# Seams of a four-layer graph network: sums, scores, normalisations, loads and moments in other places, and plain fp32 scores for the first graph of each attention layer

## What was changed

The loads of layers 1 and 2 are issued one step earlier or ahead of a store; for this each load waits for its own two buffers alone. ScalarE's and VectorE's first steps of a new layer take other places among the last of the old one (`EVICTIONS_OPENED_AFTER`, `SUMS_OPENED_AFTER`). The first graph of layers 1 and 3 takes its scores from `q_sb` and `k_sb` in plain fp32, on TensorE at the end of step -1, with no split by GpSimd; `q_sb` becomes double. The last graph of layers 1 and 3 has its own `y` (in `recip_t`), moments and rstd, its last product with v and the transposes of the reciprocals stand ahead of the projection of the graph before, and VectorE's last steps are ordered by `last_graphs`. Of the last graphs of layers 0 and 2, one is normalised by ScalarE after it has copied q of the next layer, and the other by GpSimd. Several fillers become fewer.

```diff
 OPENED_AFTER = {(0, B - 1): [-2], (0, B): [-1], (1, B - 1): [-2], (1, B): [-1], (2, B - 1): [-2], (2, B): [-1]}
 ALL_STORED_BEFORE = [0, 1, 2, 1]
-TRANSFERS_OPENED_AFTER = {**OPENED_AFTER, (2, B): [], (2, B + 1): [-1]}
+EVICTIONS_OPENED_AFTER = {**OPENED_AFTER, (1, B - 1): [], (1, B): [-2, -1]}
+SUMS_OPENED_AFTER = {(0, B - 1): [-2], (0, B + 1): [-1], (1, B): [-2], (1, B + 1): [-1], (2, B): [-2], (2, B + 1): [-1]}
+TRANSFERS_OPENED_AFTER = {(0, B - 2): [-2], (0, B): [-1], (1, B - 1): [-2, -1], (2, B - 1): [-2], (2, B + 1): [-1]}
...
@@ -383,6 +387,11 @@
             def load(self, sp, g):
+                for n in range(2):
+                    if self.L > 0 and g.is_number(n):
+                        sp.wait_ge(layers[self.L - 1].s["xt_ps"], B - 1 + n)
+                        if self.L - 1 != 2:
+                            sp.wait_ge(layers[self.L - 1].s["residual_ready"], B - 1 + n)
                 wait(sp, self.s["xt_ps"], g.count(1, -1))
                 if self.L != 2:
                     wait(sp, self.s["residual_ready"], g.count(1, -1))
...
             def y(self, g):
-                return y_pair[:, g.par] if self.L in (0, 2) else y_sb
+                if self.L in (0, 2):
+                    return y_pair[:, g.par]
+                return recip_t if g.is_number(B - 1) else y_sb
+
+            def is_apart(self, g):
+
+                return self.L in (1, 3) and g.is_number(B - 1)
+
+            def moments(self, g):
+
+                return (last_mean_var, last_rstd) if self.is_apart(g) else (mean_var, rstd)
             def dve_stats(self, dve, g):
                 dve.wait_ge(self.s["y_summed"], g.count(1, 1))
+                if self.is_apart(g):
+                    dve.wait_ge(self.s["y_var"], g.count())
                 for nt in range(NT):
...
                 last.then_inc(self.s["y_stats"], 1)
                 dve.wait_ge(self.s["y_stats"], g.count(1, 1))
-                wait(dve, self.s["rstd_ready"], g.count())
+                if not self.is_apart(g):
+                    wait(dve, self.s["rstd_ready"], g.count())
                 if self.L in (0, 2):
                     wait(dve, self.s["shift_ready"], g.count())
                 part(dve)
                 for nt in range(NT):
-                    last = nc.vector.bn_aggr(mean_var[:, nt, :], stats[:, nt, :])
+                    last = nc.vector.bn_aggr(self.moments(g)[0][:, nt, :], stats[:, nt, :])
                 last.then_inc(self.s["y_var"], 1)
             def pool_rstd(self, pool, g):
                 pool.wait_ge(self.s["y_var"], g.count(1, 1))
+                if self.is_apart(g):
+                    pool.wait_ge(self.s["rstd_ready"], g.count())
                 part(pool)
-                nc.gpsimd.tensor_scalar(var_eps[:], mean_var[:, :, 1], EPS, 1.0, ALU.add, ALU.mult
+                nc.gpsimd.tensor_scalar(var_eps[:], self.moments(g)[0][:, :, 1], EPS, 1.0, ALU.add, ALU.mult
                                         ).then_inc(self.s["var_eps_ready"], 1)
                 pool.wait_ge(self.s["var_eps_ready"], g.count(1, 1))
-                wait(pool, self.s["out_ready"], g.count())
-                nc.gpsimd.tensor_tensor(rstd[:], var_eps[:], minus_half[:], ALU.pow
+                if not self.is_apart(g):
+                    wait(pool, self.s["out_ready"], g.count())
+                nc.gpsimd.tensor_tensor(self.moments(g)[1][:], var_eps[:], minus_half[:], ALU.pow
                                         ).then_inc(self.s["rstd_ready"], 1)
             def pool_normalize(self, pool, g):
...
+                    if g.is_number(B + 1):
+                        self.pool_normalize(pool, g + -2)
                 return step
             def tensor(self, pe):
...
-                    if g.has(-3):
+                    if g.has(-3) and not g.is_number(B + 1) and not g.is_number(B + 2):
                         self.act_normalize(act, g + -3)
                     if g.has(0):
...
+                    if g.has(-2) and not g.is_number(B + 1):
                         self.dve_stats(dve, g + -2)
                     if g.has(0):
...
+                                            whole.rearrange("p t n -> p (t n)"), 1.0, 1.0, ALU.mult, ALU.mult
                                             ).then_inc(S["qk_parts"], 1)
-                    pool.wait_ge(S["qk_parts"], g.count(4, 2 * n + 1))
+                    pool.wait_ge(S["qk_parts"], g.count(4, 2 * n - 3))
                     part(pool)
                     nc.gpsimd.tensor_tensor(parts[LOW][:].rearrange("p t n -> p (t n)"),
-                                            whole[:].rearrange("p t n -> p (t n)"),
+                                            whole.rearrange("p t n -> p (t n)"),
                                             parts[HIGH][:].bitcast(F32).rearrange("p t n -> p (t n)"),
                                             ALU.subtract).then_inc(S["qk_parts"], 1)
...
-                    if g.has(1):
-                        split(g + 1, 0, q_sb, q_parts)
-                        split(g + 1, 1, k_sb, k_parts)
+                    if g.has(1) and not g.is_number(-1):
+                        split(g + 1, 0, q_sb[:, 1 - g.par], q_parts)
+                        split(g + 1, 1, k_sb[:], k_parts)
                     if g.has(-1) and not g.is_number(B):
                         o_low(g + -1)
-                    if g.has(-2) and not g.is_number(B + 1):
+                    if g.has(-2) and (self.L == 1 or not g.is_number(B) and not g.is_number(B + 1)):
                         self.pool_normalize(pool, g + -2)
                 return step
...
                         pe.wait_ge(layers[self.L - 1].s["y_summed"], B)
-                    if ot == 0:
-                        pe.wait_ge(S["qk_parts"], g.count(4, 4))
+                    if ot == 0 and g.is_number(0):
+                        pe.wait_ge(S["q_ready"], 1)
+                        pe.wait_ge(S["k_ready"], 1)
+                    elif ot == 0:
+                        pe.wait_ge(S["qk_parts"], g.count(4))
                     wait(pe, S["max_ready"], g.count(H, ot * HG))
+                    if g.is_number(0):
+                        for qt in range(NT):
+                            for a in range(HG):
+                                head = slice(a * DH, (a + 1) * DH)
+                                last = nc.tensor.matmul(ps[:, BANK_S + a, qt * N:(qt + 1) * N],
+                                                        q_sb[head, 0, ot, qt * P:(qt + 1) * P],
+                                                        k_sb[head, ot, :], start=True, stop=True)
+                        last.then_inc(S["scores_ps"], 1)
+                        return
                     for qt in range(NT):
                         for i, (b, c) in enumerate(((HIGH, HIGH), (HIGH, LOW), (LOW, HIGH))):
                             for a in range(HG):
...
                 def step(g):
-                    now, after, before = g.has(0), g.has(1), g.has(-1)
+                    now, after, before = g.has(0), g.has(1), g.has(-1) and not g.is_number(B)
+                    if g.is_number(-1):
+                        for name in (["mi_scaled"] if self.L == 1 else ["wh_ready", "e_src_ready"]):
+                            pe.wait_ge(layers[self.L - 1].s[name], B)
                     if g.is_number(0):
                         if self.L == 3:
                             pe.wait_ge(layers[2].s["max_ready"], B)
-                        busy(16, BANK_O)
-                        scores(g, 0)
+                        busy(8, BANK_O)
                     if after:
                         q(g + 1)
-                    if g.is_number(0):
-                        busy(14, BANK_O)
                     if now:
                         transpose_probs(g, 0)
                     if g.is_number(0):
-                        busy(7, BANK_O)
+                        busy(5, BANK_O)
                     if before:
                         pv(g + -1, 1)
                     if now:
@@ -870,6 +908,8 @@
                         transpose_probs(g, 4)
                         pv(g, 0)
                         transpose_probs(g, 5)
+                    if g.is_number(-1):
+                        scores(g + 1, 0)
                     if g.has(2):
                         if after:
                             pe.wait_ge(S["v_ready"], g.count(1, 2))
@@ -880,9 +920,11 @@
                         transpose_probs(g, 6)
                     if g.is_number(B - 1):
                         transpose_probs(g, 7)
+                        pv(g, 1)
+                        transpose_recip(g)
                     if g.is_number(B):
-                        busy(20, BANK_PT)
-                    if before:
+                        busy(9 if self.L == 1 else 14, BANK_PT)
+                    if g.has(-1):
                         project_out(g + -1, 0)
                         project_out(g + -1, 1)
                     if now and not g.is_number(B - 1):
...
```

(82 more changed lines are left out.)

## What the kernel has to compute

```python
def _layernorm(x, axis=-1, eps=1e-05):
    m = jnp.mean(x, axis=axis, keepdims=True)
    v = jnp.var(x, axis=axis, keepdims=True)
    return (x - m) / jnp.sqrt(v + eps)
...
    # layer 0
    out = deg[None, :, None] * (mi + b) + jnp.einsum('ij,bjo->bio', a, mj)
...
    # layers 1 and 3
    q = split_heads(h @ Wq.T + bq)
    k = split_heads(h @ Wk.T + bk)
    v = split_heads(h @ Wv.T + bv)
    scores = jnp.einsum('bhqd,bhkd->bhqk', q, k) * scale
    scores = jnp.where(mask, -jnp.inf, scores)
    attn = jax.nn.softmax(scores, axis=-1)
    out = jnp.einsum('bhqk,bhkd->bhqd', attn, v)
    out = out.transpose(0, 2, 1, 3).reshape(b, n, D_MODEL)
    return out @ Wo.T + bo
...
    # layer 2
    logits = e_src[:, :, None] + e_dst[:, None, :]
    logits = jnp.where(logits >= 0, logits, NEG_SLOPE * logits)
    logits = jnp.where(mask, -jnp.inf, logits)
    attn = jax.nn.softmax(logits, axis=-1)
    out = jnp.einsum('bnm,bmd->bnd', attn, Wh)
...
    x = _layernorm(x + _L0_gnn_ref(x, adj, L0_gnn_W, L0_gnn_b), axis=-1)
    x = _layernorm(x + _L1_gnn_ref(x, adj, ...), axis=-1)
    x = _layernorm(x + _L2_gnn_ref(x, adj, ...), axis=-1)
    x = _layernorm(x + _L3_gnn_ref(x, adj, ...), axis=-1)
```

## Where the time went without the edit

| what | value |
|---|---|
| time, median of 3 runs | 1330.05 us (1329.84 to 1331.29) |
| time of the profiled execution, its span | 1329.33 us, 1327.1 us |
| busy: PE, DVE, ACT, POOL | 1286.9, 1046.4, 1059.9, 824.6 us |
| chain that ended last: PE, DVE, issue, ACT, POOL, DMA | 83%, 8%, 4%, 2%, 1%, 1% |
| layer 0, from 27 to 158 us: PE busy | 130.44 of 131.00 us |
| seam 0 to 1, 158 to 200: PE, DVE, ACT, POOL busy | 38.67, 26.71, 23.33, 20.79 of 42.00 us |
| layer 1, 200 to 636: PE busy | 434.75 of 436.00 us |
| seam 1 to 2, 636 to 690: PE, DVE, ACT, POOL busy | 46.53, 38.25, 35.56, 20.06 of 54.00 us |
| layer 2, 690 to 818: PE, DVE busy | 124.95, 117.07 of 128.00 us |
| seam 2 to 3, 818 to 868: PE, DVE, ACT, POOL busy | 45.33, 32.34, 33.95, 21.51 of 50.00 us |
| layer 3, 868 to 1292: PE busy | 424.00 of 424.00 us |
| end, 1292 to 1327: PE, DVE, ACT, POOL busy | 24.17, 22.19, 19.70, 18.54 of 35.00 us |
| granted clock of PE | 1.00 in each stretch, 0.98 in the last |
| one step of layer 0 on the chain | 4.62 us |
| split scores of four heads on the chain (L763, 24 matmuls) | 0.94 us |

### One profiled run, no edit

How to read it: one execution, slowest core, us unless ns; L and a number is a source line. 1 busy time by engine, 2 the same in 40 slices (tenths; PEclk the granted TensorE clock), 3 DMA queues, 4 the chain that set the end, 5 groups by cost and what they waited for, 6 DMA issues and landing times.

```text
span 1327.1 us, 42751 instructions
## 1 busy us (share of the span) xinstructions
PE 1286.9 (97%) x13008; PEld 1105.6 (83%) x13008; DVE 1046.4 (79%) x3847; ACT 1059.9 (80%) x3187; POOL 824.6 (62%) x1162
## 2 busy tenths in 40 slices
PE   7999989999999999999899999899999999999996
PEld 6888888888888888888689888788888888888885
DVE  5788867887878787878678998578788878787886
ACT  3444459989898999899768787689998898889985
POOL 3455645777777777777523333467777777777775
PEclk9999999999999999999999999999999999999999
DMA  5233310110100011000022222100011001100100
GB/s 151 97 115 117 103 73 24 40 37 32 40 36 35 32 40 39 32 32 34 33 97 103 103 101 89 49 34 34 34 40 40 32 32 40 40 32 32 40 26 33
DMA packets 50749, 71.90 MB, mean 54 GB/s; under 512 B 6000, under 2 KB 26096, under 8 KB 50672
## 3 DMA queue, kind: packets, MB, share of 16 engines
q1 hardware_dynamic: 50672, 70.93, 15.0%
HBM read 12.20 MB, written 8.39 MB: 16 GB/s over the span
## 4 chain that ended last, share of the span: by engine, by line
PE 83%; DVE 8%; issue 4%; ACT 2%; POOL 1%; DMA 1%; DVEq 1%; SPq 0%; POOLq 0%; ACTq 0%
PE ps L245 38%; PE ps L783 19%; PE ps L800 9%; PE ps L763 9%; PE ps L413 3%; PE ps L819 2%; PE ps L1166 2%; DVE stats L444 1%; DVE probs L1248 1%; DVE probs_t L1259 1%; DVE probs_t L1305 1%; ACT probs L918 1%; DMA x_in<-x_res 1%; DMA x_res<-in_L_gnn_Wo 0%; DVE mean_var L452 0%
## 5 line engine op out<-in xcount | busy, mean ns | idle before, releaser
L918 ACT ACTIVATE probs<-probs,neg_max 128x256 f32<-128x256 f32 x1024 | 510.2, 502 | 48.1 <-DVE neg_max L998 45.2
L998 DVE CUSTOM_DVE_ANT_0 probs<-ps,mask 128x256 f32<-128x256 f32 x1024 | 385.1, 419 | 156.8 <-PE ps L763 155.6
L783 PE MATMUL ps<-ident,probs 128*128 128x128 f32 x2048 | 322.4, 280 | 9.3 <-ACT probs L918 4.9
L783 PEld LDWEIGHTS ps<-ident,probs 128*128 128x128 f32 x2048 | 224.3, 140 | 82.0 <-DVE probs_t L1008 36.2
L459 POOL TENSOR_SCALAR var_eps<-mean_var 128x2 f32<-128x2 f32 x128 | 24.7, 193 | 277.0 <-DVE mean_var L452 277.0
L918 ACT ACTIVATION_READ_ACCUMULATOR probs<-probs,neg_max 128x1 f32 x1024 | 195.5, 191 | 0.0
L1008 DVE COPY probs_t<-ps 128x512 f32<-128x512 f32 x256 | 176.4, 689 | 23.1 <-PE ps L783 22.8
L928 ACT ACTIVATE probs_t<-ps 128x512 f32<-128x512 f32 x256 | 150.8, 589 | 35.1 <-PE ps L783 35.1
L471 POOL TENSOR_SCALAR y_out<-y_sb,mean_var,rstd 128x256 f32<-128x256 f32 x124 | 151.8, 1228 | 0.5 <-POOL rstd L463 0.5
L800 PE MATMUL ps<-probs_t,v_sb 128*32 128x256 f32 x2048 | 137.0, 385 | 1.3 <-ACT probs_t L928 1.3
L675 POOL TENSOR_SCALAR recip_rep<-recip,defined 128x256 f32<-128x256 f32 x128 | 59.7, 477 | 110.9 <-DVE recip L1013 110.9
(11 more groups left out here) (193 smaller groups left out, 3833.0 us busy)
## 6 DMA issues: line engine op xcount, KB each, us to landing
x_res<-y_out SPq DMA_DIRECT2D x96, 256.0 KB, 2.3
x_in<-x_res SPq DMA_DIRECT2D x96, 256.0 KB, 2.3
x_in<-in_x SPq DMA_DIRECT2D x32, 256.0 KB, 2.8
out_y<-y_out SPq DMA_DIRECT2D x32, 256.0 KB, 2.1
x_res<-in_L_gnn_W SPq DMA_DIRECT2D x3, 256.0 KB, 4.6
x_res<-in_L_gnn_Wq SPq DMA_DIRECT2D x2, 256.0 KB, 4.7
x_res<-in_L_gnn_Wk SPq DMA_DIRECT2D x2, 256.0 KB, 5.0
x_res<-in_L_gnn_Wv SPq DMA_DIRECT2D x2, 256.0 KB, 5.2
```

The lines of the kernel that those rows point to most:

```text
L783: last = nc.tensor.transpose(ps[:, bank, kt * N + qt * P:kt * N + (qt + 1) * P], probs[:, h, qt, kt * P:(kt + 1) * P], ident[:])
L918: last = nc.scalar.activation(probs[:, h, qt, :], probs[:, h, qt, :], ACT.Exp, bias=neg_max[:, g.par, j:j + 1], scale=-1.0, accum_out=sums ...
L998: last = nc.vector.tensor_tensor_reduce(probs[:, h, qt, :], ps[:, BANK_S + h % HG, qt * N:(qt + 1) * N], mask[:, qt, :], -SCALE, HIGHEST, ...
```

## Timing with the edit

Faster: a run takes 0.69% less time than it did.

The changed kernel takes 1320.80 us (median of 4 runs, 1319.88 to 1322.44) beside 1329.94 us before: a ratio of 0.9931, 95% interval 0.9913 to 0.9948, 9.1 us less. The forecast was 1312 us.

A forecast was written before the change was run, and what follows sets the result against it. TensorE was taken as fully busy inside the attention layers (424.00 of 424.00 us), leaving only three seams and the end: 8.5, 3, 5 and 1.5 us sum to 18 of 1330, giving 1312 us, range 1305 to 1321.

The forecast's parts named there:

- VectorE would become the new wait: At the seams: VectorE, taking on moved moments and sums, becomes the new wait and leaves a gain of 8 to 10 us.
- Seam 0 to 1: Layer 0 to 1: earlier load, no splits or normalisation before the exponentials, which start at about 179, not 187.74: 8.5 us saved.
- Seam 1 to 2: Layer 1 to 2: last store, with graph 3's load behind it, some 3 us sooner as o's last normalisation goes ahead.
- its rival, the clock: Around the seams: fewer filler transposes let TensorE's clock fall to half speed, about 1348 us; slower given 0.04.
- Seam 2 to 3: Layer 2 to 3: scores right behind v and one maximum start the exponentials near 840.7, not 845.86: 5 us saved.
- The end: End of kernel: last product with v no longer stands behind the 1.41 us projection of the graph before: 1.5 us saved.
- Plain fp32 scores: First graph's scores: plain fp32 costs about what three split passes do, 1.00 us (fp32 product with v) against 0.94.

## Afterwards

### Why the prediction was half right

The change made the kernel 9.1 us faster (1329.94 to 1320.80 us, 0.9931). The main cause is that the first graph of the two attention layers gets its scores and exponentials earlier, which brought the scores of the next graph forward by 4.9 us in layer 1 and by 5.3 us in layer 3; with the splits on GpSimd put back in front of the first scores, and all else as changed, 6.6 of the 9.1 us were gone (1327.39 us). What kept the gain from the forecast 18 us is above all the seam from layer 1 to layer 2, 5.7 us worse than forecast, where a load queued behind a store left TensorE idle and then at half clock; the seam from layer 0 to 1 gave 3.6 us less than forecast, and the end 1.0 us less.

That the time lies in the range of 1305 to 1321 us, at its edge, is in part luck. The prediction had also said that 8 to 10 us might be left because VectorE would become the new wait. The size came out, the reason did not: the chain at the seam that lost time runs over GpSimd, a store and a load, and the clock.

**Seam 0 to 1, forecast 8.5 us less, measured 4.9** (the exponentials start 5.2 us sooner, at 182.52 instead of 187.74). The prediction said that GpSimd's four splits held the first scores, and that the first load of layer 1 held the seam by a whole step of 4.62 us. The first holds: with the splits put back alone, and all else as changed, the first scores came 4.5 us later again and the whole kernel took 1327.39 us, 6.6 us more (a stretch at a granted clock of 0.71 included). The second was the step that failed. It followed the next layer's x from about 169.6 us, but until 172.9 TensorE still had layer 0's last products to do, and even with the early load the transposes start at 173.85. In the trace before it waited only 0.91 us for this load,

```profile
173.80 0.63 PE L413 MATMUL ps<-ident,x_in 128*128 128x128 f32 x4 [0.91 <-DMA x_in<-x_res]
```

and with the two loads put back to their old place the kernel took 1321.71 us, 0.9 us more, not 4.6. The chain of waits led through the load, but what a link of the chain is worth is only its lead over the next thing that would have ended last.

**Seam 1 to 2, forecast 3 us less, measured 2.7 more.** The prediction expected the last store of layer 1, and the load of graph 3 of layer 2 behind it, some 3 us sooner. Measured from the last scores of layer 1 the load starts at 25.60 us after (667.83 less 642.23) and at 25.35 us before (671.91 less 646.56). Some 1.6 us of this are a fall of the clock that came in this execution ahead of the store: in the runs with the splits back and with the first loads of layer 1 back, which had no such fall there, the load starts at 24.0 us (670.99 less 646.97, 667.51 less 643.47). So the step gave 1.3 us at best, not 3. The last normalisation of o did go ahead, but on the chain the last two normalisations of y now stand one behind the other on GpSimd, 2.3 and 2.4 us; before, the last one was VectorE's, in 0.73 us. No run put this back alone.

```profile
670.61 0.73 DVE L1035 TENSOR_SCALAR y_out<-y_sb,mean_var,rstd 128x256 f32<-128x256 f32 x2 [1.38 <-POOL rstd L463]
```

Meanwhile TensorE's work ahead of the load, with 25 fillers fewer in it, did get earlier, so its wait grew from 0.2 us to 4.63 us, and the wait brought a second cost that the prediction had named only as its rival, the clock: in the 5 us from 671 on, the granted clock was 0.53, half speed, where the same work had run at full clock before. That cost 2.4 us, nearly all of the 2.7. Both were shown by one run each. With the load alone moved ahead of the two stores, both went, and the kernel took 1313.11 us, 7.7 us less (6.5 to 7.2 us by the traces without the early fall of the clock); the stretch from the last scores of layer 1 to the weighted sum of graph 30 in layer 2 is then 5.7 us shorter than before (174.47 against 180.21), so the seam had more to give than the 3 us forecast. With the load left and the idle time filled with 34 transposes, only the clock's part went, and it took 1318.82 us, 2.0 us less. The Trainium skill (TensorE: Matmul & The Clock Gate, "What's actually happening") names two levels of the array's clock, 1.2 GHz idle and 2.4 GHz busy; the trace agrees that there are two, with a granted clock of 0.53 in the 5 us from 671 on and of 1.00 there with the idle time filled, and the same 18 matmuls in 3.86 us and in 2.14 us, a factor of 1.8.

**Seam 2 to 3, forecast 5 us less, measured 5.3.** Right in size, and only partly by the mechanism given. With the splits back this seam lost 1.9 of the 5.3 us. The other 3.5 us are by subtraction all else that was changed here; the new places of layer 2's last sum, moments and normalisation are the likely part, but were not run alone. The trace before shows them on the chain: VectorE took the sum and the moments (L1305 and those behind it) ahead of the first maximum (L998),

```profile
840.91 0.87 DVE L1305 SCALAR_TENSOR_TENSOR probs_t<-ps,src_recip,x_res 128x256 f32<-128x256 f32 x2
841.81 0.75 DVE L444 BATCH_NORM_STATS2 stats<-probs_t 128x6 f32<-128x256 f32 x2
842.75 0.25 DVE L452 BATCH_NORM_AGGREGATE mean_var<-stats 128x2 f32<-128x6 f32 x2 [0.19 <-DVE stats L444]
843.01 0.42 DVE L998 CUSTOM_DVE_ANT_0 probs<-ps,mask 128x256 f32<-128x256 f32 x1
```

and ScalarE a normalisation ahead of the first exponentials:

```profile
844.77 1.09 ACT L490 ACTIVATE y_out<-probs_t,shift,rstd 128x256 f32<-128x256 f32 x2 [3.52 <-POOL shift L482]
```

**The end, forecast 1.5 us less, measured 0.5.** The last product with v no longer stands behind the projection of 1.41 us, but it now waits for ScalarE's eviction of the last transposed probabilities, 0.78 us of idle time on TensorE, which that projection had covered:

```profile
1306.46 1.07 PE L840 MATMUL ps<-probs_t,v_sb 128*32 128x256 f32 x16 [0.78 <-ACT probs_t L970]
```

**Plain fp32 scores** were forecast to cost what three split passes do: 1.08 us for the 16 matmuls after, 0.94 us for the 24 before.

What stays open: how the 3.5 us of seam 2 to 3 divide between VectorE's sum and moments and ScalarE's normalisation; how much of the cost of the splits at seam 0 to 1 is the clock; and what the order of the last normalisations on GpSimd costs.

### What to carry to other kernels

A link on the chain of waits is worth only its lead over the next thing the engine waits for: read the idle time in front of the instruction (0.91 us here), not the distance by which the load can be moved (4.62 us). In a list of transfers worked off in order, a load that needs nothing of a store still waits for that store's data; put the loads of the next layer ahead of the last stores before tuning what feeds them (7.7 us here, at least 6.5 of them by the traces). When TensorE's work is moved ahead of a load that does not move with it, expect idle time and then a stretch at the lower clock, and price both (4.63 us of idle time and 2.4 us here). Before a difference of 1 or 2 us between two traces is put down to an edit, compare the granted clock of the same stretch in both.

### What was not expected of the hardware

The clock also fell without one long pause. Before the last projections of layer 1, from 646 to 651 us of the changed kernel's profiled execution, TensorE was busy 2.97 of 5.00 us with no idle time over 0.81 us, and from 651 to 656 the granted clock was 0.66; the product with v took 1.61 us.

```profile
646.00:651.00 5.00, 2.97 (x28) 1.76 (x28) 2.96 (x13) 4.25 (x16) 4.24 (x5) 1.00 0.00 0
651.00:656.00 5.00, 4.58 (x33) 3.65 (x34) 0.69 (x1) 0.87 (x2) 0.38 (x1) 0.66 0.44 161
```

In the run with the load moved ahead, the same work ran at a clock of 1.00 and the product took 1.07 us:

```profile
651.00:656.00 5.00, 4.22 (x44) 3.51 (x43) 1.55 (x3) 2.02 (x4) 0.94 (x2) 1.00 0.45 161
```

In the run with the first loads of layer 1 back TensorE was busy 2.97 of 5.00 us from 646 to 651 too, and the clock stayed at 1.00. Of the five profiled executions with the change, two had this fall (that of the changed kernel, and that with the fillers, where the product took 1.93 us); their code in this stretch is the same. In these two the store that follows was ready for the next load 25.6 and 25.5 us behind the last scores, in the two others with that load in its place 24.0 us. So the fall comes in some executions and not in others, and costs some 1.6 us when it does.
